# Clearing the key operands by transfers, later skip terms and unchecked table numbers in a transformer block with routed experts

### Which function is being tuned?

```python
def block(x):                                   # x: 8 x 512 x 128
    x = x + 0.5 * ffn(layernorm(x))             # expert layer 0
    x = x + attention(layernorm(x))             # 16 heads of 8, ALiBi, causal
    x = x + 0.5 * ffn(layernorm(x))             # expert layer 1

def ffn(x):
    xn = layernorm(x) * ln_gamma + ln_beta
    abel = gelu(xn @ abel_w + abel_b)
    topw, topi = top_k(xn @ moe_gate_w + moe_gate_b, 2)      # 2 of 8 experts
    w = sum(one_hot(topi, 8) * softmax(topw)[..., None], axis=-2)
    h = gelu(einsum('bsd,edh->ebsh', xn, ew1) + eb1)
    moe = einsum('bsd,bse->bsd', einsum('ebsh,ehd->ebsd', h, ew2) + eb2, w)
    for i in range(3):
        moe = moe @ expm(gens[i])
    gate = sigmoid(concat([abel, moe]) @ gc_w + gc_b)
    return x + abel * (1 - gate) + moe * gate

def attention(x):
    att = q @ k.T / sqrt(8) + slope[head] * (j - i)          # causal, softmax over j
    return softmax(att) @ v @ o_w + o_b
```

### Which lines change?

kZ's zeros and constant rows now come together, as transfers from a constant in memory that spans all 128 partitions: kZ's first operand in eight pieces of two heads and half of the second one on SyncE's queue in the set-up, the rest (eight heads) on ScalarE's queue at pairs 36 and 38 of layer 0. The memsets are gone. In layer 1, VectorE's three parts of each abel term come two pairs later. Register loads of table numbers no longer emit a comparison with their bounds.

```diff
+KEY_PIECES = (NH // 2, NH // NG)
...
             if early(b, 1):
-                engine.wait_ge(bias_in[u], 16 * (1 + NQ))
-                engine.wait_ge(keys_zeroed[u], 2)
+                engine.wait_ge(bias_in[u], 16 * (1 + KEY_PIECES[u]))
...
+        def key_rows(engine, u, first, n):
+
+            q = first // NG
+            engine.dma_start(kZ[u][:, first:first + n, :].bitcast(FP32),
+                             bias_k_r[:, q:q + 1, :].bitcast(FP32).to_broadcast([P, n, SEQ])).then_inc(bias_in[u], 16)
+
...
             sp.wait_ge(cst, ZEROED + 1)
-            for g in range(3):
+            def key_rows_of(g):
+
+                z_sent_up_to(sp, g)
+                key_rows(sp, 0, 2 * g, 2)
+
+            keep_abel(0)
+            sp.wait_ge(bias_cast, 32)
+            key_rows(sp, 1, NG, NG)
+            for g in range(1, 3):
                 keep_abel(g)
             zero_gaps(0)
+            for g in range(2):
+                key_rows_of(g)
             for g in range(3, CH - 2):
                 keep_abel(g)
+                if g > 3:
+                    key_rows_of(g - 2)
             for q in range(X_TOP):
                 load_x(0, q)
+            key_rows_of(4)
             for g in range(CH - 2, CH):
                 keep_abel(g)
             sp.wait_ge(w2T_pe, 4)
             for q in range(X_TOP, X_BUFS):
                 load_x(0, q)
+            for g in range(5, CH - 1):
+                key_rows_of(g)
+            key_rows(sp, 0, 2 * (CH - 1), 2)
             zero_gaps(1)
+            z_sent_up_to(sp, CH - 1)
+            key_rows(sp, 1, 0, NG)
...
             def first_experts():
 
-                for g in range(CH - 1):
-                    z_sent_up_to(pool, g)
-                zero_keys(0, 0)
-                zero_keys(0, 1)
-                z_sent_up_to(pool, CH - 1)
-                zero_keys(1, 0)
                 for b in range(2):
                     gather(b)
...
                 v_place(0, 0)
-                abel_terms_gone(pool)
-                zero_keys(1, 1)
                 gather(2)
...
-            pool.dma_start(bias_k_r, bias_k_c[ROW_MAX:P, :, :]).then_inc(bias_cast, 16)
+            pool.dma_start(bias_k_r, bias_k_c).then_inc(bias_cast, 16)
...
-                u, q = divmod(n - 2, NQ)
-                if q == 0:
-                    for g in range(CH - 1) if u == 0 else range(CH - 1, CH):
-                        z_sent_up_to(act, g)
-                if (u, q) == (1, NQ // 2):
+                if n == 2:
                     abel_terms_gone(act)
-                act.dma_start(kZ[u][ROW_MAX:P, NG * q:NG * q + NG, :].bitcast(FP32),
-                              bias_k_r[:, q:q + 1, :].bitcast(FP32).to_broadcast([P - ROW_MAX, NG, SEQ])).then_inc(bias_in[u], 16)
+                key_rows(act, 1, NG * n, NG)
...
-                    for n, at in enumerate((4, 6, 10, 12, 14, 16, 18, 20, 36, 38)):
+                    for n, at in enumerate((4, 6, 36, 38)):
...
-                            tables[run % 2][0:1, 0, NT * i:NT * (i + 1)], engines=(mybir.EngineType.DVE,), min_val=0, max_val=E - 1)[1]
+                            tables[run % 2][0:1, 0, NT * i:NT * (i + 1)], engines=(mybir.EngineType.DVE,), min_val=0, max_val=E - 1, skip_runtime_bounds_check_because=BOUNDED)[1]
...
-                    c, part = divmod(p - 5, 3)
+                    c, part = divmod(p - (7 if layer else 5), 3)
```

More of the change, by code:

```diff
@@ L55 @@
 EARLY_LOADS = 3
+BOUNDED = "counts of comparisons, at most the expert's or row's number, with a clamp at the last expert in the table"
+KEY_PIECES = (NH // 2, NH // NG)
 def x_slots():
@@ L172, in macaron_block @@
     abel_in, abel_act = (nc.dram_tensor(n, (CH * SEQ, D), FP32, kind="Internal").ap() for n in ("abel_in", "abel_act"))
-    bias_q_r, bias_k_r = (nc.dram_tensor(n, (P - ROW_MAX, a, SEQ), FP32R, kind="Internal").ap() for n, a in (("bias_q_r", NG), ("bias_k_r", NQ)))
+    bias_q_r, bias_k_r = (nc.dram_tensor(n, (p, a, SEQ), FP32R, kind="Internal").ap()
+                          for n, p, a in (("bias_q_r", P - ROW_MAX, NG), ("bias_k_r", P, NQ)))
     ctx = ExitStack()
@@ L392, in macaron_block @@
         bias_in = [sem(f"bias_in{u}") for u in range(2)]
-        keys_zeroed = [sem(f"keys_zeroed{u}") for u in range(2)]
         set_dve = Steps(sem("set_dve"), 10**6)
@@ L655, in zero_gaps @@
                         filled_i[0:1, E // 2 * half:E // 2 * (half + 1)], engines=(mybir.EngineType.SP,), min_val=0,
-                        max_val=(E - 1) * REGION + CH * SEQ)[1]
+                        max_val=(E - 1) * REGION + CH * SEQ, skip_runtime_bounds_check_because=BOUNDED)[1]
                     for e, start in enumerate(starts, E // 2 * half):
@@ L676, in load_x @@
                     tables[run % 2][0:1, 1, NT * n:NT * (n + 1)], engines=(mybir.EngineType.SP,), min_val=0,
-                    max_val=E * (REGION + P) - P)[1]
+                    max_val=E * (REGION + P) - P, skip_runtime_bounds_check_because=BOUNDED)[1]
                 for t, start in enumerate(starts):
@@ L861, in beside_experts @@
                     send_z(2 * CH - 1, ((p - 14) // 2,), range(2 * (p % 2), 2 * (p % 2) + 2))
-            def zero_keys(u, half):
-                g_.memset(kZ[u][0:ROW_MAX, NH // 2 * half:NH // 2 * (half + 1), :].bitcast(FP32), 0.0
-                          ).then_inc(keys_zeroed[u], 1)
             def first_experts():
-                for g in range(CH - 1):
-                    z_sent_up_to(pool, g)
-                zero_keys(0, 0)
-                zero_keys(0, 1)
-                z_sent_up_to(pool, CH - 1)
-                zero_keys(1, 0)
                 for b in range(2):
@@ L1186, in hidden @@
                             tables[run % 2][0:1, 0, NT * n:NT * (n + 1)], engines=(mybir.EngineType.Activation,), min_val=0,
-                            max_val=E - 1)[1]
+                            max_val=E - 1, skip_runtime_bounds_check_because=BOUNDED)[1]
                     up_to(act, up_ok, layer, p + 1)
@@ L2182, in up @@
                         chosen_e[q] = nc.values_load_multi_w_load_instructions(
-                            tables[run % 2][0:1, 0, NT * n:NT * (n + 1)], engines=(mybir.EngineType.PE,), min_val=0, max_val=E - 1)[1]
+                            tables[run % 2][0:1, 0, NT * n:NT * (n + 1)], engines=(mybir.EngineType.PE,), min_val=0, max_val=E - 1, skip_runtime_bounds_check_because=BOUNDED)[1]
                     up_to(pe, x_out, layer, q + 1)
```

### What does the profiler show before the change?

How to read it: one execution, slowest core, us unless ns; L and a number is a source line. 1 busy time by engine, 2 the same in 40 slices (tenths; PEclk the granted TensorE clock), 3 DMA queues, 4 the chain that set the end, 5 groups by cost and what they waited for, 6 DMA issues and landing times.

```text
span 948.5 us, 18400 instructions
## 1 busy us (share of the span) xinstructions
PE 717.2 (76%) x5103; PEld 538.0 (57%) x5103; DVE 575.8 (61%) x2057; ACT 414.4 (44%) x931; POOL 487.2 (51%) x588
## 2 busy tenths in 40 slices
PE   2465675876796798997988889899986867857770
PEld 1355565865795465654646556465643467747760
DVE  2675447755865785775757767576671234656438
ACT  3144201534361066464645546455554634524430
POOL 2665556042122646476866766463445544465562
PEclk9976766997897799999998989999997977887895
DMA  8322230463226323113041230302103034232444
GB/s 219 122 67 63 81 103 15 121 156 102 76 74 158 88 53 76 31 43 96 5 113 28 58 84 11 86 13 63 45 13 94 12 99 142 61 87 80 99 168 149
DMA packets 86703, 77.15 MB, mean 81 GB/s; under 512 B 14497, under 2 KB 72492, under 8 KB 86444
## 3 DMA queue, kind: packets, MB, share of 16 engines
q1 hardware_dynamic: 71240, 51.21, 20.4%
q0 software_dynamic: 8800, 18.93, 6.7%
q10 hardware_dynamic: 6564, 5.83, 2.4%
HBM read 36.79 MB, written 30.34 MB: 71 GB/s over the span
## 4 chain that ended last, share of the span: by engine, by line
PE 48%; DVE 17%; issue 12%; another core or an unknown queue 8%; ACT 6%; SPq 3%; ACTq 2%; DVEq 1%; DMA 1%; POOL 0%; POOLq 0%
PE bank L2341 8%; PE bank L2366 7%; PE bank L2196 7%; PE bank L2294 7%; PE bank L2210 5%; SPq L565 2%; PE pair L2137 2%; ACT arena L1195 2%; ACT arena L1260 2%; PE pair L2389 1%; DVE x_all L1702 1%; DVE arena L1489 1%; PE bank L2170 1%; PE bank L2271 1%
## 5 line engine op out<-in xcount | busy, mean ns | idle before, releaser
L1260 ACT ACTIVATE arena<-bank 128x512 f32<-128x512 f32 x320 | 185.8, 600 | 191.2 <-PE bank L2341 144.6
L2341 PE MATMUL bank<-qT,kZ 128*128 128x512 f32 (+3 forms) x512 | 159.5, 383 | 17.6 <-issue 8.4
L930 POOL TENSOR_SCALAR_AFFINE_SELECT arena<-arena 128x256 f32<-128x256 f32 (+1 forms) x192 | 94.3, 515 | 148.5 <-ACT arena L1260 147.7
L2294 PE MATMUL bank<-kZ,qT 128*128 128x512 f32 (+3 forms) x512 | 152.2, 369 | 21.9 <-DVE mx L1843 6.6
L1195 ACT ACTIVATE arena<-bank,hidden_bias 128x128 f32<-128x128 f32 x320 | 91.6, 372 | 142.5 <-PE bank L2196 80.6
L2196 PE MATMUL bank<-arena 128*128 128x128 f32 x640 | 101.6, 307 | 43.8 <-DVE arena L1761 19.0
L2294 PEld LDWEIGHTS bank<-kZ,qT 128*128 128x128 f32 x512 | 92.3, 206 | 65.9 <-issue 21.9
L2210 PE MATMUL bank<-w_rot,arena 128*128 x640 | 106.8, 306 | 25.5 <-ACT arena L1195 12.4
L1840 DVE TENSOR_REDUCE mx<-bank 128x1 f32<-128x512 f32 x128 | 87.3, 682 | 62.3 <-PE bank L2268 49.3
L2196 PEld LDWEIGHTS bank<-arena 128*128 128x128 f32 x640 | 88.5, 213 | 52.7 <-issue 42.0
L899 POOL DMA_INDIRECT y_rows<-arena x80 | 80.5, 1007 | 64.8 <-DVE arena L1714 47.7
(11 more groups left out here) (275 smaller groups left out, 1259.1 us busy)
## 6 DMA issues: line engine op xcount, KB each, us to landing
arena<-z_rows SPq DMA_DIRECT2D x160, 66.0 KB
qT<-parts SPq DMA_DIRECT2D x42, 128.0 KB
kZ<-parts SPq DMA_DIRECT2D x168, 32.0 KB
y_rows<-arena SPq DMA_DIRECT2D x20, 264.0 KB, 3.2
beside_kZ<-y_rows SPq DMA_DIRECT2D x7, 528.0 KB, 3.8
z_rows<-in_spare SPq DMA_DIRECT2D x4, 528.0 KB, 6.4
z_rows<-in_spare SPq DMA_DIRECT2D x32, 66.0 KB
w<-in_ew SPq DMA_DIRECT2D x2, 1024.0 KB, 6.2
```

The costliest lines, as they stand in the source:

```text
L930: g_.affine_select(out=cut, in_=cut, compare_op=ALU.is_ge, fill=0.0, base=0, pattern=[[0, 2], [0, blocks], [1, P]], channel_multiplier=-1) ...
L1260: a_(dst, src, ACT.Exp).then_inc(exp_ok.sem, 1)
L2294: mm(outp, qT[u][:, t, query_tile * P:(query_tile + 1) * P], kZ[u][:, h, 0:keys], start=start, stop=False, skip_group_check=(kind != "full"))
L2341: return mm(outp, kZ[u][:, h, lo:lo + P], qT[u][:, t, lo:SEQ], start=start, stop=True, skip_group_check=(kind != "full"))
```

### What were the times without the change?

| | before |
| --- | --- |
| median of 3 runs | 959.78 us (955.29 to 961.11) |
| profiled execution | 950.21 us, span 948.5 us, granted clock 0.880 |
| 0 to 158 us, set-up | TensorE busy 84.4 us, DMA share 0.43 (to 90 us) and 0.25 (to 158 us) |
| 158 to 290 us, expert layer 0 | TensorE busy 105.8 us of 132 |
| 335 to 755 us, attention | TensorE busy 372.2 us of 420 |
| 755 to 926 us, expert layer 1 | TensorE busy 124.6 us of 171 |
| four GpSimd memsets of kZ | 3.5 us each, between 147.5 and 273.6 us |

### What was predicted before the run?

Attention, the longest stage, keeps its work; the gains are waits around the expert layers, the memsets' largest. 959.8 - 7 - 2 - 5 - 2 + 3 gives about 947 us, range 934 to 958 us.

### Did it help?

Change in run time: -3.4%.

The changed kernel takes 922.14 us in the median of ten runs, against 954.15 us before, measured beside it: a ratio of 0.9661 (0.9628 to 0.9693), 32 us less. The profiled execution took 924.73 us against 950.21 us, at a mean granted clock of 0.882 against 0.880, so the clock explains nothing of it. These two executions are only 25.5 us apart: before, a shorter one than the median was traced, after, a longer one.

A forecast was written before the change was run, and what follows sets the result against it.

The forecast's parts named there:

- the comparisons: Expert layer 1, idle time ahead of VectorE's copies (29.7 us): the bounds comparisons are only a small part; 2 us off.
- mostly register loading: Expert layer 1: the idle 29.7 us in front of VectorE's copies was read as mostly register loading.
- TensorE often runs ahead: Expert layer 1: TensorE often runs ahead, a reason to put leaving out the comparisons at only 2 us.
- The key operands: Set-up and end of layer 0: transfers replace memsets; 7 us and 2 us off, 3 us back.
- the fourth: Near layer 0's end: the fourth memset stretched a pair of VectorE copies to 2.71 us; 2 us off.
- 3 us back for the transfers: Mostly 100 to 170 us: about 6 MB more written into kZ delay expert rows and set-up transfers; 3 us lost.
- the largest term: Before the first expert product: three GpSimd memsets stretch five VectorE copies to 8.27 us while TensorE idles; 7 us off.
- The later abel terms: Expert layer 1: two pairs later, about half of VectorE's 12.5 us wait for ScalarE's abel outputs goes; 5 us off.

### Why the direction was right and the size wrong

The forecast was 947 us, 12.8 us less than the 959.8 us measured first, with a range down to 934 us; the kernel took 922.14 us, 32 us less than the 954.15 us beside it. The step that failed is one term of the sum: the comparisons, with which each engine tests a number that it loads from the table of experts against its bounds. They were put at 2 us, since the idle time in which they stand was read as loading and TensorE was held to run ahead.

**The comparisons, forecast at 2 us, are the main cause: 17 us.** Left out alone, they took the kernel before from 955.8 to 938.51 us (ratio 0.9804, 0.9737 to 0.9870, which is 12 to 25 us); put back alone, they took the changed kernel to 939.99 us, some 15 us by the ratios. The place is the same both times: without them the two expert layers were 9.2 and 5.7 us shorter in the kernel before, 9.2 and 5.6 us in the changed one, in one trace each. The forecast called VectorE's idle time ahead of its weight copies "mostly register loading". The trace before had the answer in the rows of the loads' own line: one load for four numbers, 0.34 us, and for each number a register operation of 0.19 us and an assertion of 0.02 us, a new number every 0.28 us. Four comparisons in a row are 1.1 us, three times the load; with all of them left out, and nothing else, VectorE's idle time for issue ahead of the copies fell from 43.6 us to 4.2 us, and all its idle time there from 73.5 us to 38.2 us. Without them the program also has some 1340 of 18400 instructions fewer to load (1.08 MB on the two queues for instructions in place of 1.18 MB); whether that gave a part of the 17 us was not tried.

**"TensorE often runs ahead" was wrong too.** Where TensorE hardly waited, a quad was 4.83 to 4.90 us long; with the comparisons gone from TensorE's own stream alone it was 4.47 us. That is 0.4 us in each quad of that stretch, and no other engine's comparisons account for it: with VectorE's out, the quad stayed at 4.87 us, and with ScalarE's and SyncE's out at 4.83 us.

**But no one engine holds the 17 us.** Left out on VectorE alone, the comparisons gave 0.45% (interval 0.06 to 0.84%), on TensorE alone 0.37%, on ScalarE and SyncE alone 0.43%: 1.25% in sum, against 1.96% (1.30 to 2.63%) on all four. The engines pass each quad on to one another, and an engine that gets free finds another wait: with its comparisons gone VectorE had 38 us less of idle time for issue ahead of the copies, but only 25 us less of all idle time there, and the kernel took 4 to 7 us less. Between the medians the three parts give 6.6, 4.8 and 5.1 us, 16.4 us in sum against 17.3 us. So whether the difference by the ratios, 0.7%, is the effect of taking out all of them together or lies within the uncertainty stays open.

**The key operands, forecast at 6 us net (7 us for three memsets, 2 us for the fourth, 3 us back for the transfers), gave 10 us.** With the transfers alone in place of the memsets, the kernel took 945.62 us against 955.8 us (7 to 13 us by the interval). The reading of the largest term was right: while GpSimd wrote its memsets, five copies of VectorE took 8.27 us and now take 1.18 us; in the five further kernels that kept the memsets, the first expert product came at 160.8 to 161.5 us, in the three without them at 151.1 to 153.0 us. What the fourth memset gave was not measured by itself. In the trace before, a single copy stood through the memsets; the first copy and the last of the three memsets:

```profile
150.57 7.46 DVE L1761 COPY arena<-w 128x256 f32 x1 [2.14 <-issue]
...
154.39 3.50 POOL L865 MEMSET kZ<- 96x4096 f32 x1
```

The Trainium skill, in "SBUF — State Buffer", section "Who interferes with whom", says that a copy of VectorE in one of its two-port modes needs the port pair that it shares with GpSimd, and that whichever comes second is blocked fully for the length of the other's instruction. The copy that stood until the memsets were over agrees with the block; but it stood past the end of the first memset and of the second, longer than one instruction of 3.50 us. In which mode the copies ran, no run shows.

**What the transfers cost came at another place than forecast.** The 3 us were put down for the set-up, with most of the added data between 100 and 170 us. Of the 8 MB of key rows, 3 MB were issued before 100 us, 3 MB in that stretch and 2 MB at the end of layer 0. No loss shows in the set-up, though 8.30 MB moved between 90 and 160 us in place of 4.64 MB: TensorE turned the first rows for the experts at 148.45 us, 148.55 us before, and layer 0 got no longer (133.3 us with the transfers alone, 132.9 us before). Instead the first scores of attention waited longer for their keys. TensorE's timeline there, before and then after:

```profile
297.89 0.80 PE L2294 MATMUL bank<-kZ,qT 128*128 128x512 f32 x1 [6.43 <-DMA kZ<-oT]
```

```profile
286.21 0.79 PE L2301 MATMUL bank<-kZ,qT 128*128 128x512 f32 x1 [11.28 <-DMA kZ<-oT]
```

The wait went from 6.4 to 11.3 us. In the 20 us ahead of it (266.0 to 286.2 us) the DMA engines were busy 92% and moved 218 GB/s; in the 15 us ahead of it before (283 to 298 us) 64%, 159 GB/s. The two last pieces of the second key operand, 1 MB each on ScalarE's queue in place of 256 KB, are issued at 264.7 and 270.4 us, and the transfers of the first batch's operands, on SyncE's queue, then took longer both to issue and to land. From the first of them to the last one's landing, the chain of waits has 14.2 us before (283.61 to 297.85 us) and 19.4 us after (266.74 to 286.17 us): 3.2 us more are spent issuing, one issue alone taking 2.32 us where the others take 0.7 us, and 2.0 us more in the last landing. The landing before, then that issue and the landing after:

```profile
294.50 3.35 DMA kZ<-oT
```

```profile
271.99 2.32 SPq L566
...
280.86 5.31 DMA kZ<-oT
```

All four kernels with the transfers show 9.9 to 11.5 us from the last expert product to the first score, all those with the memsets 6.4 to 7.0 us. That these two pieces alone cause it was not tried. So a cost of the size forecast was there, 4 to 5 us, but for another reason than the one given: that the net came out within 4 us of the forecast is in part luck.

**The later abel terms, forecast at 5 us, gave 3 to 6 us.** Put back to the old pairs in the changed kernel they took it to a ratio of 0.9691, against 0.9661; added to the transfers alone they gave 945.62 to 939.99 us. The wait of VectorE for ScalarE, 12.5 us in five waits, is gone, and with the old pairs it is there again (13.4 us); layer 1 then takes 153.4 us in place of 145.9 us, so in one trace each the stage shows more than the kernel's time. The size is not known better than that.

The parts add up to the whole: 15 to 17, 10 and 3 to 6 us are 28 to 33 us, and 32 us were measured. Each part is uncertain by several us, so the sum is a check on their size and no proof that nothing else is in it.

### What carries over to other kernels?

Before an idle time for "issue" is put down to the instruction that one sees in the source, look at the sequencer's rows of that line: a load of four numbers was one instruction, and its bounds were eight. Where engines hand a tile round, work that stands in the instruction stream of all of them has to be priced on all of them together: here each of three groups gave 4 to 7 us, and all together 17 us. One engine's idle time, however large, is no measure of it. And a memset on GpSimd beside copies on VectorE cost here what the copies held up, 8.7 us of TensorE's time, whatever GpSimd had to spare.

### What did the runs show of the hardware that was not expected?

- A comparison of one register number with its bounds takes 0.15 to 0.19 us plus an assertion of 0.02 us on an engine's sequencer, more than the number's share of the load (0.34 us for four).
- TensorE's sequencer did not hide four of them behind 4.5 us of products: 0.4 us of them showed in every quad of a stretch in which TensorE hardly waited.
- One copy of VectorE that takes 0.29 us undisturbed stood for 7.46 us, through the ends of two GpSimd memsets of 3.50 us each and until a third was over.
- 3.7 MB more between 90 and 160 us (66 to 119 GB/s in the mean) came with no delay that shows there; 1.5 MB more, issued within 6 us just ahead of short transfers that an engine waits for, came with 4.8 us more of waiting.
